# Attention in a decoder layer: the weighted values one slot later, the copy of the sums on ScalarE, and position rows in four pieces

## The diff under test

Weighted values of a tile are multiplied one slot after its transposes instead of in the same slot, ahead of the slot's products instead of behind them; partial sums and the combining matmul follow one slot later. `take` moves from VectorE to ScalarE, and `values` goes behind `total`. A head's position rows come in four transfers of 1024 columns, in the batches 0, 1 and 2 of the head before (two of them in batch 2), where there were two of 2048 columns in batches 0 and 1.

```diff
--- before.py
+++ after.py
@@ -392,7 +392,9 @@
         LAG = 8
         READ = 3
         TURN = LAG + 2
-        SLOTS = NG + TURN + 2
+        WEIGH = TURN + 1
+        JOIN = TURN + 2
+        SLOTS = NG + JOIN + 1
 
         def valid(g):
 
@@ -416,12 +418,13 @@
 
                 rsplit, qsplit = d["rsplit"], d["qsplit"]
 
-                def load_positions(h, g):
-                    if g == 0:
-                        rows = rsplit[0:1, h * DH:(h + 1) * DH, :].to_broadcast([2, DH, RW])
+                def load_positions(h, piece):
+                    low, cols = piece // 2, slice(piece % 2 * L, piece % 2 * L + L)
+                    if low:
+                        rows = rsplit[1:2, h * DH:(h + 1) * DH, cols]
                     else:
-                        rows = rsplit[1:2, h * DH:(h + 1) * DH, :]
-                    pool.dma_start(rp[2 * g * DH:(2 + g) * DH, h % 2, :].bitcast(fp32), rows).then_inc(s_rp, 16)
+                        rows = rsplit[0:1, h * DH:(h + 1) * DH, cols].to_broadcast([2, DH, L])
+                    pool.dma_start(rp[2 * low * DH:(2 + low) * DH, h % 2, cols].bitcast(fp32), rows).then_inc(s_rp, 16)
 
                 def load_queries(m):
                     load(qv, 0, qsplit[QV], m, s_qv)
@@ -444,8 +447,8 @@
                     nc.gpsimd.tensor_copy(qu[HALF + 2 * DH:HALF + KR, m % 2, :],
                                           qu[HALF:HALF + DH, m % 2, :]).then_inc(s_twice, 1)
 
-                for g in range(2):
-                    load_positions(0, g)
+                for piece in range(4):
+                    load_positions(0, piece)
                 load_queries(0)
                 load_content_queries(0)
                 for g in range(2):
@@ -465,9 +468,11 @@
                         for g in range(2):
                             pool.wait_ge(s_u, m * TPB + 3 + g)
                             load_keys(m, g)
-                    if b < 2 and h + 1 < H:
+                    if b < 3 and h + 1 < H:
                         pool.wait_ge(s_u, m * TPB + 5)
                         load_positions(h + 1, b)
+                        if b == 2:
+                            load_positions(h + 1, 3)
                     if m + 1 < NH:
                         repeat_queries(m + 1)
                     if m >= 1:
@@ -522,7 +527,7 @@
                         if it == 0:
                             pe.wait_ge(s_twice, 2 * m + 1 if m < 2 else 2 * m)
                             if b == 0:
-                                pe.wait_ge(s_rp, (h + 1) * 32)
+                                pe.wait_ge(s_rp, (h + 1) * 64)
                         if g >= 1:
                             pe.wait_ge(s_ub, g)
                         edge = it * P + P
@@ -556,17 +561,19 @@
                         last.then_inc(s_tr, 1)
 
                 def combine(g):
-                    it = g % TPB
+                    m, it = g // TPB, g % TPB
                     pe.wait_ge(s_pb, g + 1)
+                    if it == 0 and m > 0:
+                        pe.wait_ge(s_fin, m)
                     nc.tensor.matmul(po[:, P + it * VW:P + (it + 1) * VW], pb[:, g % 2, :], sel[:, :],
                                      start=True, stop=True).then_inc(s_comb, 1)
 
                 def weighted(g):
                     pe.wait_ge(s_pt, g * 2 + 2)
+                    if g >= 1:
+                        pe.wait_ge(s_pb, g)
                     if g % TPB == 0:
                         pe.wait_ge(s_vh, g // TPB + 1)
-                        if g > 0:
-                            pe.wait_ge(s_fin, g // TPB)
                     for j in range(TPB):
                         c = 32 * (j % 4)
                         last = nc.tensor.matmul(po[c:c + 32, 0:P], vh[:, j, :], pt[:, g % 2, j * P:(j + 1) * P],
@@ -576,11 +583,11 @@
                 for s in range(SLOTS):
                     if valid(s - TURN):
                         transposes(s - TURN)
-                    if valid(s - TURN - 1):
-                        combine(s - TURN - 1)
+                    if valid(s - JOIN):
+                        combine(s - JOIN)
+                    if valid(s - WEIGH):
+                        weighted(s - WEIGH)
                     products(s, s - LAG)
-                    if valid(s - TURN):
-                        weighted(s - TURN)
 
             @block.scalar
             def _(act):
@@ -602,13 +609,22 @@
                         act.wait_ge(s_comb, g - 1)
                     nc.scalar.activation(pb[:, g % 2, :], po[:, 0:P], ACT.Copy).then_inc(s_pb, 1)
 
+                def take(m):
+                    act.wait_ge(s_comb, m * TPB + TPB)
+                    if m > 0:
+                        act.wait_ge(s_fs, m * 3)
+                    nc.scalar.activation(on[:, :, :], po[:, P:P + TPB * VW].rearrange("p (i e) -> p i e", e=VW),
+                                         ACT.Copy).then_inc(s_fin, 1)
+
                 for s in range(SLOTS):
                     if valid(s - LAG - 1):
                         exponential(s - LAG - 1)
                     if valid(s):
                         keep_rows(s)
-                    if valid(s - TURN):
-                        partials(s - TURN)
+                    if valid(s - WEIGH):
+                        partials(s - WEIGH)
+                    if s >= JOIN + TPB - 1 and (s - JOIN) % TPB == TPB - 1:
+                        take((s - JOIN) // TPB)
 
             @block.vector
             def _(dve):
@@ -636,11 +652,6 @@
                     h, b = m // B, m % B
                     nc.vector.tensor_copy(vh[:, :, 0:VW].unsqueeze(2),
                                           t.vx[:, b * TPB:(b + 1) * TPB, h:h + 1, :]).then_inc(s_vh, 1)
-
-                def take(m):
-                    dve.wait_ge(s_comb, m * TPB + TPB)
-                    nc.vector.tensor_copy(on[:, :, :], po[:, P:P + TPB * VW].rearrange("p (i e) -> p i e", e=VW))\
-                      .then_inc(s_fin, 1)
 
                 def finish(m):
                     h, b = m // B, m % B
@@ -653,16 +664,14 @@
                     xs = t.x[:, b * TPB:(b + 1) * TPB, h * DH:(h + 1) * DH]
                     nc.vector.tensor_tensor(xs, xs, on[:, :, 0:DH], ALU.add).then_inc(s_fs, 1)
 
-                for s in range(SLOTS):
-                    done = s - TURN - TPB
-                    if done >= 0 and done % TPB == 0:
-                        take(done // TPB)
+                for s in range(SLOTS + 1):
+                    done = s - JOIN - TPB
                     if valid(s - TURN):
-                        if (s - TURN) % TPB == 0:
-                            values((s - TURN) // TPB)
                         evacuate(s - TURN)
                     if valid(s - LAG):
                         total(s - LAG)
+                    if valid(s - TURN) and (s - TURN) % TPB == 0:
+                        values((s - TURN) // TPB)
                     if done >= 0 and done % TPB == 0:
                         finish(done // TPB)
```

## The program it belongs to

```python
AC = jnp.einsum('bhid,bhjd->bhij', q + u_bias[None, :, None, :], k)
BD = jnp.einsum('bhid,hjd->bhij', q + v_bias[None, :, None, :], rp)
BD = _rel_shift(BD)
attn = jax.nn.softmax((AC + BD) * scale, axis=-1)
out = jnp.einsum('bhij,bhjd->bhid', attn, v)
```

## Where the time went without the edit

| | us |
|---|---|
| median of 3 runs (lowest, highest) | 2469.61 (2459.12, 2484.81) |
| the profiled execution's own time | 2470.83 |
| its span in the profile | 2468.8 |
| busy in the span: TensorE, VectorE, ScalarE, GpSimd | 2097.3, 1867.1, 1602.2, 497.0 |
| hardware DMA queue, share of 16 engines' span | 69.1% |
| software DMA queue (GpSimd's), share | 7.4% |

### One profiled run, no edit

How to read it: one execution, slowest core, us unless ns; L and a number is a source line. 1 busy time by engine, 2 the same in 40 slices (tenths; PEclk the granted TensorE clock), 3 DMA queues, 4 the chain that set the end, 5 groups by cost and what they waited for, 6 DMA issues and landing times. The chain is left out here.

```text
span 2468.8 us, 57001 instructions
## 1 busy us (share of the span) xinstructions
PE 2097.3 (85%) x20980; PEld 1674.6 (68%) x20980; DVE 1867.1 (76%) x3583; ACT 1602.2 (65%) x2307; POOL 497.0 (20%) x612
## 2 busy tenths in 40 slices
PE   6959889888898888888988989888677999779993
PEld 3637667677676676766766767777455777778993
DVE  5529788888888898878878888889777777464564
ACT  2438677787787887777777778778234666434551
POOL 1011111111111111111111111111102000645134
PEclk8959999999999999999899999999787999599997
DMA  7779999999999999999999999999104000315454
GB/s 268 277 256 390 364 388 374 383 403 387 376 397 385 404 397 382 389 362 390 368 370 401 379 376 402 370 387 409 47 7 167 2 0 0 91 65 176 141 156 141
DMA packets 273005, 705.33 MB, mean 286 GB/s; under 512 B 75643, under 2 KB 113007, under 8 KB 271727
## 3 DMA queue, kind: packets, MB, share of 16 engines
q1 hardware_dynamic: 207471, 649.25, 69.1%
q0 software_dynamic: 65280, 52.64, 7.4%
HBM read 337.22 MB, written 364.38 MB: 284 GB/s over the span
## 5 line engine op out<-in xcount | busy, mean ns | idle before, releaser
L596 ACT ACTIVATE ub<-pu 128x1152 f32<-128x1152 f32 x512 | 580.4, 1134 | 338.2 <-DMA ring<-ub 198.1
L629 DVE CUSTOM_DVE_ANT_0 sc<-pa,bd 128x1024 f32<-128x1024 f32 x512 | 625.6, 1222 | 164.6 <-PE pa L514 143.7
L622 DVE COPY pt<-pp 128x512 f32<-128x512 f32 x1024 | 660.4, 685 | 60.3 <-PE pp L553 32.3
L589 ACT ACTIVATE sc<-sc,mn 128x1024 f32<-128x1024 f32 x512 | 589.1, 1151 | 15.4 <-DVE mn L629 1.0
L553 PE MATMUL pp<-ident_sb,sc 128*128 128x128 f32 x4096 | 580.5, 287 | 1.0 <-ACT sc L589 1.0
L553 PEld LDWEIGHTS pp<-ident_sb,sc 128*128 128x128 f32 x4096 | 456.2, 145 | 107.0 <-issue 105.5
L510 PE MATMUL pu<-rp,qv 48*128 48x384 f32 (+2 forms) x1920 | 441.1, 348 | 27.5 <-POOL qv L440 15.2
L572 PE MATMUL po<-pt,vh 128*32 128x128 f32 x8192 | 339.2, 285 | 106.5 <-DVE pt L622 95.1
L514 PE MATMUL pa<-kk,qu 48*128 48x512 f32 x1024 | 386.9, 458 | 0.0
L572 PEld LDWEIGHTS po<-pt,vh 128*32 128x32 f32 x8192 | 197.0, 111 | 236.1 <-DVE pt L622 214.9
L510 PEld LDWEIGHTS pu<-rp,qv 48*128 48x128 f32 x1920 | 299.3, 194 | 46.5 <-issue 17.4
(11 more groups left out here) (211 smaller groups left out, 2796.6 us busy)
## 6 DMA issues: line engine op xcount, KB each, us to landing
ring<-ub SPq DMA_DIRECT2D x512, 576.0 KB, 9.7
bd<-ring SPq DMA_DIRECT2D x512, 512.0 KB, 8.7
qsplit<-parts SPq DMA_DIRECT2D x48, 512.0 KB, 4.6
xsort<-zeros SPq DMA_DIRECT2D x16, 624.0 KB, 6.8
sorted_x<-xsort SPq DMA_DIRECT2D x78, 128.0 KB, 2.2
ysort<-zturned SPq DMA_DIRECT2D x78, 128.0 KB, 1.8
qv<-qsplit POOLq DMA_DIRECT2D x64, 128.0 KB, 9.4
qu<-qsplit POOLq DMA_DIRECT2D x64, 128.0 KB, 8.4
```

What stands on the lines that cost most here:

```text
L589: nc.scalar.activation(sc[:, g % 4, :], sc[:, g % 4, :], ACT.Exp, scale=-1.0, bias=mn[:, g % 4:g % 4 + 1]).then_inc(s_exp, 1)
L596: nc.scalar.activation(ub[:, g % 4, :].rearrange("p (c n) -> p c n", c=3), pu[:, :, 0:UB], ACT.Copy).then_inc(s_ub, 1)
L622: nc.vector.tensor_copy(pt[:, g % 2, c * 512:(c + 1) * 512], pp[:, c, :]).then_inc(s_pt, 1)
L629: nc.vector.tensor_tensor_reduce(out=sc[:, g % 4, :], in0=pa[:, :], in1=bd[:, g % 4, :], scale=1.0, scalar=3e38, op0=ALU.add, op1=ALU.min, ...
```

## Forecast, written ahead of the run

The prediction took bytes over DMA rate to bound the attention stage, with the engines close behind. It took 31 us (13 for the order, 18 for position loads) from 2470 to reach 2439, and predicted 2440 us, range 2398 to 2474.

## Timing with the edit

The edit cost 0.93% of the run time.

The changed kernel is slower: a median of 2495.13 us (2491.38 to 2499.82, 11 runs) against 2471.1 us of the kernel before (11 runs), a ratio of 1.0093 with a 95% interval of 1.0074 to 1.0113. The span of its profile is 2498.0 us against 2468.8. From VectorE's first to its last `total` the attention stage takes 1603.9 us (165.6 to 1769.5) against 1574.0 us (167.2 to 1741.2): the loss of some 30 us lies in this stage.

The account below looks back on a forecast made before the run.

Parts of the forecast that it names:

- the new order: Attention stage, each batch: of 0.6 us above the bytes' time, a third seems to be had, 0.2 x 64 = 13 us.
- the smaller position loads: Position loads, pieces of half the size over three batches: return 1.2 us of 2.15 us disturbance, x 15 heads = 18 us.
- bytes over rate bound the stage: Attention stage: DMA engines never free, share 1.03 to 1.05; a 23.2 us batch moves 9.37 MB, 22.6 us at 414 GB/s.
- VectorE's part: Each batch: VectorE's 0.75 us matmul wait and 0.30 us copy move to ScalarE; on VectorE alone 1.05 x 64 = 67 us.
- `take` on ScalarE: Batch's copy moved from VectorE: ScalarE gains 0.30 us a batch, which it has free; slower case: next matmul delayed 0.3 us.
- The other side: Attention stage, slower case: position pieces disturb three batches, ScalarE's copy delays matmuls; 27 us more, 2497 us; slower's chance 0.08.

## Review

### Why the prediction was wrong

The prediction was 2440 us, 2398 to 2474, as 13 us won by the new order and 18 us by the smaller position loads; measured were 2495.13 us, 0.9% slower.

**Main cause.** The change put the weighted values between the combining matmul and the products. TensorE runs in order, the combining matmul waits for ScalarE's copy of the partial sums, that copy stands behind ScalarE's copy of the position product, and that one waits for the products. Each slot now goes once around this loop. It takes 3.13 us, where before a slot in a quiet stretch took 2.62 us and the loop fitted into it. A batch of eight slots takes 25.1 us, where three of a head's four batches took 23.5 to 23.9 us. With nothing but the two ScalarE copies swapped in the changed kernel it took 2451.02 us, and with nothing but the weighted values put behind the products again 2443.09 us, against 2495.13 us.

**The step that failed: "bytes over rate bound the stage", and the new order counted only as a gain.** The prediction held the DMA queue for the bound, with a share of 1.03 to 1.05, and took from it that the engines' order could win or lose little. It counted that TensorE's wait for the transposed weights goes away, 13 us with VectorE's part, and put the longer way from one slot to the next at nothing, without a reason. The wait did go (from 106.5 to 0.4 us), but the weighted values now delayed the products. The timeline of the kernel before held what was needed: the way from one `pb` copy to the next took 2.62 us, and the weighted values take 0.58 us of TensorE's queue; with them inside and without a late write's 0.06 us it comes to the measured 3.13 us, and seven slots of 3.1 us and one of 3.36 us (with the copy of the sums, `take`) are 25.1 us a batch. Against the mean of 24.7 us that is 0.4 x 64 = 26 us more, 2497 us. In place of a gain of 13 us the new order, with two position transfers as before, cost 57 us (2524.83 us).

**The size of the gain was not the fault.** With the weighted values put behind the products again the kernel took 2443.09 us, 15 us less than the position pieces alone (2458.15 us) and within 4 us of the forecast. So where the loop is open, the new order wins about what the prediction gave it. That the sum comes out so close is partly chance, since the pieces won less than was said.

**The share of the DMA engines was read as a proof.** In the changed kernel it is 1.02 too, and there a quarter of the ring's traffic (half of each skewed read) could be left out with no effect (2498.68 us). The bound was real in the kernel before, where the same cut took the time to 2346.34 us; what hinted at it was ScalarE's 198.1 us of waits for the ring's writes. A bound of one kernel need not be that of the next: 25.1 us a batch stands above the bytes' limit.

**The position pieces** (a head's position rows in four transfers instead of two) were to win 18 us. On the kernel before, alone, they won 10 us (2458.15 against 2467.87 us): the right sign, a bit more than half the size. The disturbance of the fourth batch went down by 2.9 us, and 1.0 and 0.6 us of it came back in the first and second. Beside the longer loop they won 30 us, since the new order without them took 2524.83 us. That is why the loss is only 0.9%.

**`take` on ScalarE**, the copy of a batch's sums, was called free, and its delay of the next matmul was put on the other side with 0.3 us a batch. The timeline bears out the delay: the slot with `take` takes 3.36 us, the others 3.11 in the mean. By that, an estimate of 0.25 x 64 = 16 us in the changed kernel belongs to it. No run was made for it alone.

**The other side**, the case for slower, named 2497 us, close to what came, but that is luck. Of its 27 us, 19 were `take`'s delay, which is of about that size; 8 were position pieces that disturb a third batch, and the pieces were a gain; and the weighted values inside the loop, without which the kernel took 2443.09 us with `take` on ScalarE all the same, are not in it. The stated range ended at 2474 us, below this case.

**What stays open.** With the loop opened, batches still vary between 21 and 30 us. The one of the kernel before that was looked at, of 31.5 us, holds a wait of 6.01 us for a write of the ring; what delays such writes was not isolated beyond the halved read. That the bytes limit the kernels with the loop opened too is argued from ScalarE's waits for the ring's writes, 196.6 and 238.9 us, and no run left bytes out there. Nor was moving `values` behind `total` tried by itself.

### What to carry to other kernels

Where an operation is moved inside an in-order queue, write down the loop that goes through the queues (who waits for whom, and what stands in front of it), and add it up from the timeline before and after the move; an operation that starts without waiting can still lengthen the loop that it now stands in. Removing one engine's visible wait tells nothing of that. And a DMA share near 1 does not say that the kernel waits for its transfers (1.02 in both kernels here, and in one of them a quarter of the traffic cost nothing): look for waits that a transfer ends.

### What the hardware showed beside it

The slower kernel has the higher TensorE clock: from 250 to 1650 us the granted clock is 1.00 of full speed after, and 0.96 before. In the kernel before, ScalarE waited 6.01 us for a write of the ring, and TensorE was idle behind it; windows of 6 us (clock third from the end), and TensorE's timeline:

```profile
1044.00:1050.00 6.00, 4.80 (x60) 3.83 (x60) 3.49 (x6) 3.95 (x6) 1.04 (x1) 1.00 1.03 403
1050.00:1056.00 6.00, 0.76 (x7) 0.52 (x5) 2.43 (x4) 0.95 (x1) 0.00 (x0) 0.84 0.86 335
1056.00:1062.00 6.00, 5.60 (x41) 4.43 (x41) 2.62 (x5) 3.73 (x6) 0.58 (x1) 0.59 0.76 233
1062.00:1068.00 6.00, 4.99 (x64) 4.09 (x63) 5.27 (x13) 4.90 (x6) 1.16 (x2) 1.00 1.00 336
```

```profile
1049.67 1.09 PE L553 MATMUL pp<-ident_sb,sc 128*128 128x128 f32 x8
1056.40 0.61 PE L561 MATMUL po<-sel,pb 128*128 128x17 f32 x2 [5.64 <-ACT pb L603]
...
1059.31 1.85 PE L553 MATMUL pp<-ident_sb,sc 128*128 128x128 f32 x8
...
1062.57 1.09 PE L553 MATMUL pp<-ident_sb,sc 128*128 128x128 f32 x8
```

After the gap of 5.64 us the clock stood at 0.59 on average between 1056 and 1062 us, part of it at the lower of the two levels (1.2 instead of 2.4 GHz), and eight transposes took 1.85 us instead of 1.09. So one late write costs the wait and then slower matmuls. The even pace of the changed kernel, with no wait above 1.6 us on ScalarE's `ub` copy in this stretch, has no such drops. That this hides some of its loss is argued and not shown: no run was made for it.

In that stretch the DMA share fell to 0.86 and 0.76 and the rate to 335 and 233 GB/s. The fastest slice of 12.5 us that was read of the kernel before moved 416 GB/s. The Trainium skill, "Perfetto Trace Analysis", section "Roofline", puts the 16 DMA engines of a core at about 435 GB/s together; the traces agree in that no slice that was read lies above it, and the mean of 384 GB/s in the kernel before lies 12% below it.
